# Graph convolution on one Trainium2 core: 30 of the first hop's additions of adjacency tiles made by loads that add in SBUF, with another order of products

## The chip, the core and the metric

The kernel runs on one core of a Trainium2 chip. Its engines run side by side, each through its own queue in order, and meet at semaphores: TensorE (PE) multiplies, VectorE (DVE), ScalarE (ACT) and GpSimd (POOL) work elementwise, SyncE (SP) issues transfers. ACT and POOL can issue transfers too. GpSimd can't reach PSUM. The metric is device time of the program in microseconds, less is better. The kernel before takes 972.18 us, the median of 3 runs (970.66 to 973.86).

## The reference

`x` is 8 x 2048 x 128, `adj` 2048 x 2048, float32. The adjacency is passed twice, so the two chains of propagations are one, and the weights of equal powers can be added.

```python
h = jnp.maximum(_layernorm(x, axis=-1), 0.0)
# _chebyshev: xs[k] = adj^(k+1) @ h, k = 0, 1, 2, by einsum('ij,bjc->bic')
parts = [h[..., None], _chebyshev(adj, h, 3), _chebyshev(adj, h, 3)]
y = jnp.einsum('bnik,iok->bno', jnp.concatenate(parts, axis=3), weight)
return x + y
```

## The kernel before, in words

The result is computed as nested sums: four projections of h by the weights first (in the chip's first 112 us or so), then three hops. Each hop multiplies the adjacency A by the running state and adds the next projection to it. The state lies in `u_blocks`, in 8 blocks of 4 rows of 128x512.

A hop is a product of block matrices (A in 4x4 blocks of 512, the state in 4x2 blocks), and it is done with 26 block products instead of 32: PRODUCTS lists, for each, the signed blocks of A that are summed for its left side, the signed blocks of the state that are summed for its right side, and the blocks of the next state to which the result is added or from which it is subtracted. One product is two steps (halves h = 0, 1), so a hop has 52 steps and the kernel 156. This text numbers steps and products of the first hop from 0: product r is steps 2r and 2r+1. A step is 24 matmuls of 128x128 by 128x512: four right rows, two results, and three matmuls for each, since each operand is split in a high and a low part (`a_hi`, `a_lo`; `r_ring`).

What is done for a product besides the matmuls:
- Left sums, in the first hop alone. 128x1024 tiles of A are loaded from `panels` to slots (a_raw holds five; spare blocks of u_blocks hold more; A_SLOT says which slot each load takes). LEFTS lists for each product its loads, each with the events that free the slot again, its additions with the events that each waits for, and the tile to split. GPSIMD_ADDS and VECTOR_ADDS say where in the two engines' queues each addition stands: GpSimd's by the number k of the right row before which it is done (k = 4r to 4r+3 belong to product r), VectorE's by five places in each step. `(24, 1)` is the second addition of step 24. The finished sums are stored to `a_sums` by ScalarE's queue, and the later hops load them.
- Splitting the tile: for step t ScalarE copies it to PSUM (`ps_left`, drawn as ps_proj, L854) and rounds it into `a_hi` (L857) once step t-2 is through, that is when step t-1 begins; VectorE subtracts for `a_lo` (L984).
- Right sums on GpSimd (`add_right`, L717), one or two additions for each of four rows; ScalarE then copies to PSUM and rounds (L891, L894), VectorE subtracts (`right_lo`, L999). For products 5 and 7 of the first hop (R_BY_VECTOR) VectorE adds them in PSUM (L993).
- `gather` (L1021) on VectorE adds each result from PSUM to its target blocks. Where consecutive products share targets, PSUM goes on accumulating.

VectorE's queue in step t is: gather of the last step's second result, left_lo for step t+1, gather of this step's first result, then right_lo of two rows for the next product; its left additions stand between these. Each engine's queue is in order, so a waiting instruction holds all that is behind it. SyncE's queue holds the loads in step order, each behind the wait for its slot; the blocks of the next projection are loaded to u_blocks from the same queue (Y_LOADS, and Y_PLAN in the later hops) once nothing reads the old block.

Of the kernel before, what the change touches and what calls it, by code (L numbers as in the profile page):

```python
# [53 lines left out]
SP = 2  # L54
STEPS = TOTAL * SP
BLOCKS = [31, 41, 42, 32, 21, 22, 12, 11]

# [45 lines left out]

    (((23, (("split", 8), ("added", 9, 0))),),
     (),
     ((8, 23), ("landed", 8, 23))),

    (((32, (("split", 9),)),),
     (((9, 32), (9, 32), (8, 23), -1, (("landed", 9, 32), ("landed", 8, 23))),),
     ((9, 32), ("added", 9, 0))),  # L110

    (((32, (("split", 10),)),),
     (),
     ((10, 32), ("landed", 10, 32))),
# [16 lines left out]
    (((44, (("split", 14),)), (43, (("added", 14, 0),)), (41, (("added", 14, 2), ("added", 15, 1), ("split", 17)))),  # L131
     (((14, 44), (14, 44), (14, 43), -1, (("landed", 14, 44), ("landed", 14, 43))),
      ((14, 44), (14, 44), (12, 24), -1, (("added", 14, 0), ("added", 12, 0))),
      ((14, 44), (14, 44), (14, 41), -1, (("added", 14, 1), ("landed", 14, 41)))),
     ((14, 44), ("added", 14, 2))),

    (((42, (("added", 15, 0), ("split", 16))),),
     (((12, 24), (15, 42), (12, 24), -1, (("landed", 15, 42), ("added", 12, 3), ("split", 13), ("added", 14, 1))),
      ((12, 24), (12, 24), (14, 41), -1, (("added", 15, 0), ("landed", 14, 41)))),
# [20 lines left out]
    (((13, (("split", 20),)),),  # L160
     (),
     ((20, 13), ("landed", 20, 13))),

    (((21, (("split", 23),)), (41, (("added", 21, 0),)), (14, (("split", 21),))),
     (((21, 21), (21, 21), (21, 41), 1, (("landed", 21, 21), ("landed", 21, 41))),
      ((21, 14), (21, 21), (21, 14), -1, (("added", 21, 0), ("landed", 21, 14)))),
     ((21, 14), ("added", 21, 1))),

    (((11, (("split", 22),)), (13, (("added", 22, 0),))),
     (((22, 11), (22, 11), (22, 13), 1, (("landed", 22, 11), ("landed", 22, 13))),  # L170
# [918 lines left out]
```

## Time and profile before

| what | before |
|---|---|
| time, median of 3 runs | 972.18 us (970.66 to 973.86) |
| time of the profiled execution | 973.39 us |
| its span | 971.6 us |
| PE busy | 961.0 us (99%) |
| DVE, ACT, POOL busy | 780.7, 630.3, 613.1 us |
| granted TensorE clock, mean | 0.998 |

The span is the time from the first to the last instruction; the execution took 1.8 us more. PE busy is nearly the span, so what is left to gain or lose at a given number of matmuls is the time in which PE waits and the time in which its clock is low. "Idle before" an instruction is written in brackets with what ended it. A row with xN in the timeline merges N instructions in a row. The granted clock is given as a share of the full one, which is 2.4 GHz; the lower level, 1.2 GHz, is half of it.

### The profile page before, as it was taken

The numbers are of one execution on the slowest core, as the hardware profiler recorded it, in microseconds if no ns is written. First come the engines' busy times: TensorE is split into PE (matmuls) and PEld (weight loads), VectorE is DVE, ScalarE is ACT, GpSimd is POOL, SyncE is SP. The second block draws the span as 40 slices with busy tenths as digits, with TensorE's granted clock in tenths as the row PEclk, the third lists the DMA queues.
The fourth block names the chain that finished last, engine by engine and source line by source line (L and its number), as shares of the span: only waits on it lengthen the run. The fifth ranks groups of instructions, "written<-read, shape, count | busy, mean of one in ns | idle before, by whom it ended". The sixth has DMA issues, their size and how long they took to land.

```text
span 971.6 us, 13494 instructions
## 1 busy us (share of the span) xinstructions
PE 961.0 (99%) x4296; PEld 795.0 (82%) x4296; DVE 780.7 (80%) x1316; ACT 630.3 (65%) x1070; POOL 613.1 (63%) x415
## 2 busy tenths in 40 slices
PE   9999999999999999899999999999999999999998
PEld 7888888888788888788888888888888888888887
DVE  6889698868878887698678879888897778779875
ACT  6899887776777776555555556565656555555652
POOL 3335599989999987743466276767874573294340
PEclk9999999999999999999999999999999999999999
DMA  5999978847644787832234225556642324224433
GB/s 178 293 255 283 277 285 292 300 176 271 227 174 152 281 291 251 326 107 100 96 141 141 91 105 206 195 185 231 214 151 99 105 91 145 94 91 170 154 129 130
DMA packets 57879, 181.70 MB, mean 187 GB/s; under 512 B 5968, under 2 KB 5968, under 8 KB 55248
## 3 DMA queue, kind: packets, MB, share of 16 engines
q1 hardware_dynamic: 48592, 155.67, 47.6%
q10 hardware_dynamic: 9216, 25.17, 6.6%
q8 instruction: 34, 0.56, 0.2%
q14 instruction: 37, 0.30, 0.1%
HBM read 136.77 MB, written 44.04 MB: 186 GB/s over the span
## 4 chain that ended last, share of the span: by engine, by line
PE 93%; DMA 2%; POOL 2%; issue 1%; DVE 0%; ACT 0%; SPq 0%; POOLq 0%; DVEq 0%; ACTq 0%
PE ps_proj L794 27%; PE ps_proj L795 27%; PE ps_proj L796 27%; PE ps_proj L767 3%; PE ps_proj L769 3%; PE ps_proj L768 3%; DMA a_raw<-panels 2%; POOL a_raw L691 2%; PE ps_turn L750 1%; PE ps_proj L801 1%; DMA a_sums<-a_raw 1%; POOL u_blocks L691 1%; DVE a_lo L984 0%; POOL r_sum L717 0%; ACT a_hi L857 0%
## 5 line engine op out<-in xcount | busy, mean ns | idle before, releaser
L794 PE MATMUL ps_proj<-r_ring,a_hi 128*128 128x512 f32 x1248 | 486.6, 390 | 5.0 <-DVE a_lo L984 3.2
L795 PE MATMUL ps_proj<-r_ring,a_hi 128*128 128x512 f32 x1248 | 486.1, 389 | 0.0
L796 PE MATMUL ps_proj<-r_ring,a_lo 128*128 128x512 f32 x1248 | 486.0, 389 | 0.0
L1021 DVE TENSOR_TENSOR u_blocks<-u_blocks,ps_proj 128x512 f32<-128x512 f32 x468 | 307.2, 684 | 120.8 <-PE ps_proj L796 120.3
L857 ACT ACTIVATE a_hi<-a_raw 128x1024 fp32r<-128x1024 f32 x139 | 147.5, 1061 | 269.3 <-PE ps_proj L796 268.6
L717 POOL TENSOR_TENSOR r_sum<-u_blocks 128x512 f32<-128x512 f32 x172 | 235.7, 1389 | 107.7 <-ACT r_ring L894 107.1
L794 PEld LDWEIGHTS ps_proj<-r_ring,a_hi 128*128 128x128 f32 x1248 | 234.7, 188 | 55.1 <-DVE a_lo L984 3.6
L796 PEld LDWEIGHTS ps_proj<-r_ring,a_lo 128*128 128x128 f32 x1248 | 234.7, 188 | 48.7
L795 PEld LDWEIGHTS ps_proj<-r_ring,a_hi 128*128 128x128 f32 x1248 | 234.7, 188 | 48.5
L999 DVE TENSOR_TENSOR r_ring<-ps_turn,r_ring 128x512 fp32r<-128x512 f32 x308 | 197.7, 681 | 1.8 <-ACT r_ring L894 1.7
L984 DVE TENSOR_TENSOR a_lo<-a_raw,a_hi 128x1024 fp32r<-128x1024 f32 x105 | 139.1, 1325 | 21.9 <-ACT a_hi L857 21.9
L894 ACT ACTIVATE r_ring<-r_sum 128x512 fp32r<-128x512 f32 x244 | 150.3, 616 | 0.0
L891 ACT ACTIVATE ps_turn<-r_sum 128x512 f32<-128x512 f32 x240 | 139.6, 582 | 5.4 <-POOL r_sum L717 5.0
L717 POOL TENSOR_TENSOR r_sum<-r_sum,u_blocks 128x512 f32<-128x512 f32 x72 | 99.0, 1387 | 46.3 <-ACT r_ring L894 43.5
L717 POOL TENSOR_TENSOR r_sum<-u_blocks,r_sum 128x512 f32<-128x512 f32 x36 | 46.3, 1312 | 64.1 <-ACT r_ring L894 64.1
L691 POOL TENSOR_TENSOR a_raw<-a_raw 128x1024 f32<-128x1024 f32 x33 | 79.5, 2411 | 11.3 <-DMA a_raw<-panels 10.0
L984 DVE TENSOR_TENSOR a_lo<-ps_proj,a_hi 128x1024 fp32r<-128x1024 f32 x51 | 62.3, 1222 | 22.0 <-ACT a_hi L857 21.9
L725 POOL TENSOR_TENSOR u_blocks<-u_blocks,a_raw 128x512 f32<-128x512 f32 x32 | 45.2, 1417 | 28.6 <-DMA a_raw<-x_units 28.5
L685 POOL TENSOR_TENSOR r_sum<-r_sum,mean_var 128x512 f32<-128x512 f32 x24 | 27.7, 1155 | 46.4 <-DVE mean_var L943 44.3
L767 PE MATMUL ps_proj<-r_ring 128*128 128x512 f32 x128 | 52.9, 414 | 0.7 <-DVE r_ring L966 0.7
L835 ACT ACTIVATE a_raw<-ps_proj,rstd 128x256 f32<-128x256 f32 x96 | 46.7, 486 | 9.8 <-PE ps_proj L769 9.6
L769 PE MATMUL ps_proj<-r_ring 128*128 128x512 f32 x128 | 50.3, 393 | 0.0
(48 smaller groups left out, 587.6 us busy)
## 6 DMA issues: line engine op xcount, KB each, us to landing
a_raw<-panels SPq DMA_DIRECT2D x98, 512.0 KB, 3.5
a_raw<-a_sums SPq DMA_DIRECT2D x64, 512.0 KB, 3.3
y_spill<-a_raw SPq DMA_DIRECT2D x32, 512.0 KB, 4.4
u_blocks<-y_spill SPq DMA_DIRECT2D x16, 1024.0 KB, 7.0
u_blocks<-panels SPq DMA_DIRECT2D x30, 512.0 KB, 5.5
a_sums<-a_raw ACTq DMA_DIRECT2D x22, 512.0 KB, 5.0
a_raw<-x_units SPq DMA_DIRECT2D x32, 256.0 KB, 3.7
out<-u_blocks ACTq DMA_DIRECT2D x32, 256.0 KB, 2.3
```

Of the source, the lines that this page charges most:

```text
L691: nc.gpsimd.tensor_tensor(into, one, two, op).then_inc(a_added, 1)
L717: nc.gpsimd.tensor_tensor(into, first, second, ALU.add if sign > 0 else ALU.subtract).then_inc(r_added, 1)
L767: nc.tensor.matmul(bank, hi, v_lo, start=True, stop=False)
L794: nc.tensor.matmul(bank, hi, u_lo, start=j == 0 and not more, stop=False, skip_group_check=more)
L795: nc.tensor.matmul(bank, hi, u_hi, start=False, stop=False, skip_group_check=more)
L796: last = nc.tensor.matmul(bank, lo, u_hi, start=False, stop=j == QB - 1, skip_group_check=more)
L857: nc.scalar.activation(a_hi[:, t % 2, :], raw, ACT.Copy).then_inc(a_hi_ready, 1)
L891: nc.scalar.activation(ps_right[k % 2][:], right_side(k), ACT.Copy)
L894: nc.scalar.activation(r_ring[:, k % RING, 0, :], right_side(k), ACT.Copy).then_inc(r_hi_ready, 1)
L984: nc.vector.tensor_tensor(a_lo[:, t % 2, :], raw, a_hi[:, t % 2, :].bitcast(F32), ALU.subtract).then_inc(a_ready, 1)
L999: nc.vector.tensor_tensor(r_ring[:, k % RING, 1, :], raw, r_ring[:, k % RING, 0, :].bitcast(F32), ALU.subtract).then_inc(r_ready, 1)
L1021: last = nc.vector.tensor_tensor(to, to, ps_hop[e % QB], ALU.add if into[b] > 0 else ALU.subtract)
```

## The change

- 30 of the first hop's 66 left additions become loads issued from GpSimd's queue which add what they read from `panels` to the tile that is in SBUF already (`accum_op=ALU.add`). The added block is then not loaded to a slot of its own: 66 plain loads of A tiles instead of 88, and 30 adding ones. A block to be subtracted is now added by a load to the other subtracted block, and the sum of both subtracted by an engine. 22 additions stay with GpSimd (64 before), 14 go to VectorE (2 before).
- Each adding load waits, on GpSimd, for the tile's landing (or for the adding load before it on the same tile), and whoever needs the sum waits for one of eight new semaphores, `a_summed`.
- PRODUCTS has another order: products 8, 9, 10 are now 2, 3, 4; old 2 and 3 are 9 and 10; old 25 is 18, and old 18 and 19 are 24 and 25. Results are gathered to 37 targets in a hop instead of 39.
- R_BY_VECTOR is empty, so GpSimd makes 8 more right sums and VectorE 8 fewer. Block 12 instead of 22 is kept aside for the first hop; five first loads are issued early instead of four; the places of the projections' loads (Y_LOADS) move.

```diff
@@ products, of the order of which two places are shown @@
     ((43,), (31, 41), (31, 41)),
     ((43, -34), (32, 41), (42, -31)),
-    ((13, 31), (11, -32), (31, -12)),
-    ((31,), (32, -12), (-12, -32)),
+    ((23,), (21, 31), (21, 22, 31, 32)),
+    ((32, -23), (21, 31, -32), (22, 31, 32)),
...
-    ((11, 41, -12, -31), (12, -11), (12,)),
+    ((14,), (12, 22, 41), (11, 21, 42)),
+    ((22, 42, -12, -23), (21,), (21,)),
 ]
@@ LEFTS, product 12 @@
-    (((24, (("split", 15),)), (22, (("split", 12),)), (21, (("added", 12, 1),)), (32, (("added", 12, 2),))),
+    (((24, (("split", 15),)), (22, (("split", 12),)), (21, (("added", 12, 2),))),
      (((12, 24), (11, 14), (12, 24), -1, (("added", 11, 0), ("landed", 12, 24))),
-      ((12, 22), (12, 22), (12, 21), -1, (("landed", 12, 22), ("landed", 12, 21))),
-      ((12, 22), (12, 22), (12, 32), -1, (("added", 12, 1), ("landed", 12, 32))),
+      ((12, 21), None, 32, 1, (("landed", 12, 21),)),
+      ((12, 22), (12, 22), (12, 21), -1, (("landed", 12, 22), ("added", 12, 1))),
       ((12, 22), (12, 22), (12, 24), 1, (("added", 12, 2), ("added", 12, 0)))),
@@ where the additions stand @@
-    114: [(24, 3)], 118: [(25, 3)],
+    20: [(6, 0)], 25: [(7, 0)], 32: [(10, 2)], 36: [(11, 2)], 50: [(12, 2)], 55: [(13, 2)], 115: [(24, 2), (24, 3)],
+    118: [(25, 2), (25, 3)], 142: [(30, 1)], 150: [(31, 1)], 165: [(36, 2)], 170: [(37, 2)],
...
+    78: [(40, 0)], 81: [(40, 1)], 82: [(41, 0)],
+    88: [(41, 1), (42, 0), (42, 1), (43, 0)], 91: [(43, 1), (44, 0)], 92: [(45, 0)],
+    104: [(50, 0), (50, 1), (50, 2), (51, 0), (51, 1)], 108: [(51, 2)],
...
-R_BY_VECTOR = (5, 7)
+R_BY_VECTOR = ()
...
+BY_LOAD = [add for adds in GPSIMD_ADDS.values() for add in adds if LEFTS[add[0] // SP][1][add[1]][1] is None]
+GPSIMD_ORDER = [add for adds in GPSIMD_ADDS.values() for add in adds if add not in BY_LOAD]
...
+            if (t, i) in BY_LOAD:
+                j = BY_LOAD.index((t, i))
+                eng.wait_ge(a_summed[j % len(a_summed)], 16 * (j // len(a_summed) + 1))
...
             def add_left(t, i):
-                (into, one, two), op, events = left_parts(t, i)
+                (into, *parts), op, events = left_parts(t, i)
                 for event, h in events:
                     wait_left(pool, event, h)
-                nc.gpsimd.tensor_tensor(into, one, two, op).then_inc(a_added, 1)
+                if (t, i) in BY_LOAD:
+                    j, n = BY_LOAD.index((t, i)), len(a_summed)
+                    if j >= n:
+                        pool.wait_ge(a_summed[j % n], 16 * (j // n))
+                    pool.dma_start(into, parts[0], accum_op=ALU.add).then_inc(a_summed[j % n], 16)
+                else:
+                    nc.gpsimd.tensor_tensor(into, *parts, op).then_inc(a_added, 1)
```

Two places show how instructions stand now. The first is VectorE's queue from step 22 to step 24, before: L1021 is gather, L999 right_lo, L984 left_lo, and L974 a left addition ((24, 3), then (25, 3)).

```order
278 L999 TENSOR_TENSOR r_ring<-ps_turn,r_ring 128x512
279 L974 TENSOR_TENSOR u_blocks<-u_blocks 128x1024
280 L999 TENSOR_TENSOR r_ring<-ps_turn,r_ring 128x512
281 L1021 TENSOR_TENSOR u_blocks<-u_blocks,ps_proj 128x512 x2
282 L984 TENSOR_TENSOR a_lo<-ps_proj,a_hi 128x1024
283 L1021 TENSOR_TENSOR u_blocks<-u_blocks,ps_proj 128x512 x2
284 L974 TENSOR_TENSOR a_raw<-a_raw 128x1024
285 L999 TENSOR_TENSOR r_ring<-ps_turn,r_ring 128x512 x2
```

The same place after; the lines have moved by ten, so L984 is now a left addition ((24, 2), (24, 3), then (25, 2), (25, 3)), L994 left_lo, L1009 right_lo and L1031 gather.

```order
280 L1009 TENSOR_TENSOR r_ring<-ps_turn,r_ring 128x512
281 L984 TENSOR_TENSOR a_raw<-a_raw,u_blocks 128x1024
282 L984 TENSOR_TENSOR a_raw<-a_raw 128x1024
283 L1031 TENSOR_TENSOR u_blocks<-u_blocks,ps_proj 128x512 x2
284 L994 TENSOR_TENSOR a_lo<-ps_proj,a_hi 128x1024
285 L1031 TENSOR_TENSOR u_blocks<-u_blocks,ps_proj 128x512 x2
286 L984 TENSOR_TENSOR a_raw<-a_raw 128x1024
287 L984 TENSOR_TENSOR a_raw<-a_raw,u_blocks 128x1024
288 L1009 TENSOR_TENSOR r_ring<-ps_turn,r_ring 128x512 x2
```

Two additions now stand where one stood, twice: ahead of left_lo for step 24, and ahead of the right_lo of the last two rows that step 24 multiplies.

The second place is GpSimd's queue for the left sums of steps 42 to 45, before: L691 is a left addition, L717 a right one.

```order
106 L691 TENSOR_TENSOR a_raw<-a_raw,u_blocks 128x1024
107 L691 TENSOR_TENSOR u_blocks<-a_raw,u_blocks 128x1024
108 L691 TENSOR_TENSOR a_raw<-a_raw,u_blocks 128x1024
109 L691 TENSOR_TENSOR a_raw<-a_raw 128x1024
110 L691 TENSOR_TENSOR a_raw<-a_raw,u_blocks 128x1024
111 L691 TENSOR_TENSOR a_raw<-a_raw 128x1024 x2
```

After, for steps 40 to 45: L699 is an adding load, L701 a left addition, L727 a right one.

```order
100 L699 DMA u_blocks<-panels 128x1024
101 L727 TENSOR_TENSOR r_sum<-u_blocks 128x512 x3
102 L701 TENSOR_TENSOR u_blocks<-u_blocks 128x1024
103 L727 TENSOR_TENSOR r_sum<-u_blocks 128x512
104 L699 DMA a_raw<-panels 128x1024
105 L727 TENSOR_TENSOR r_sum<-u_blocks 128x512 x2
106 L701 TENSOR_TENSOR a_raw<-a_raw 128x1024
107 L699 DMA a_raw<-panels 128x1024
108 L701 TENSOR_TENSOR a_raw<-a_raw,u_blocks 128x1024
109 L699 DMA a_raw<-panels 128x1024
110 L727 TENSOR_TENSOR r_sum<-r_sum,u_blocks 128x512 x3
111 L701 TENSOR_TENSOR a_raw<-a_raw 128x1024
```

The sums of A that were made by one engine's additions in a row are now made in turns: each of the four additions L701 waits for the adding load L699 that stands ahead of it (rows 100, 104, 107, 109) to land.

## Rows read from the trace of the kernel before

**Rows 1.** The page: span, and busy time of each engine.

```profile
span 971.6 us, 13494 instructions
...
PE 961.0 (99%) x4296; PEld 795.0 (82%) x4296; DVE 780.7 (80%) x1316; ACT 630.3 (65%) x1070; POOL 613.1 (63%) x415
```

**Rows 2.** PE's waits, whole span: total us, times, longest.

```profile
PE ps_proj L794 <- DVE a_lo L984: 3.2, 1, 3.2
PE ps_proj L794 <- DVE r_ring L999: 1.9, 1, 1.9
```

**Rows 3.** Timeline of PE at the earlier wait: start, us, instruction, [idle before].

```profile
244.02 0.39 PE L796 MATMUL ps_proj<-r_ring,a_lo 128*128 128x512 f32 x1
246.29 0.50 PE L794 MATMUL ps_proj<-r_ring,a_hi 128*128 128x512 f32 x1 [1.88 <-DVE r_ring L999]
```

**Rows 4.** Timeline of PE at the later wait.

```profile
391.73 0.39 PE L796 MATMUL ps_proj<-r_ring,a_lo 128*128 128x512 f32 x1
395.27 0.80 PE L794 MATMUL ps_proj<-r_ring,a_hi 128*128 128x512 f32 x1 [3.15 <-DVE a_lo L984]
...
398.75 0.39 PE L796 MATMUL ps_proj<-r_ring,a_lo 128*128 128x512 f32 x1
```

**Rows 5.** Stretches: PE, PEld, DVE, ACT, POOL busy, clock, DMA share, GB/s.

```profile
116.00:240.00 124.00, 124.00 (x548) 102.37 (x547) 104.05 (x146) 94.05 (x139) 117.28 (x67) 1.00 0.74 264
240.00:250.00 10.00, 8.12 (x36) 6.41 (x35) 9.08 (x11) 6.48 (x12) 9.92 (x6) 1.00 0.76 284
388.00:402.00 14.00, 10.85 (x42) 8.52 (x41) 7.92 (x11) 7.22 (x11) 13.92 (x10) 0.88 0.64 241
```

**Rows 6.** The chain that ended last, ahead of the later wait: start, us, what.

```profile
382.24 4.68 DMA a_raw<-panels
...
389.54 2.39 POOL a_raw L691
```

**Rows 7.** Timeline of ACT: rounding of steps 22, 23 and 36.

```profile
226.77 1.06 ACT L857 ACTIVATE a_hi<-a_raw 128x1024 fp32r<-128x1024 f32 x1 [1.39 <-PE ps_proj L796]
...
232.21 1.06 ACT L857 ACTIVATE a_hi<-a_raw 128x1024 fp32r<-128x1024 f32 x1 [1.39 <-PE ps_proj L796]
...
305.11 1.07 ACT L857 ACTIVATE a_hi<-u_blocks 128x1024 fp32r<-128x1024 f32 x1 [1.39 <-PE ps_proj L796]
```

**Rows 8.** Timeline of DVE: the two left additions and the split of step 35.

```profile
236.80 1.22 DVE L974 TENSOR_TENSOR u_blocks<-u_blocks 128x1024 f32<-128x1024 f32 x1
...
243.34 2.29 DVE L974 TENSOR_TENSOR a_raw<-a_raw 128x1024 f32<-128x1024 f32 x1 [0.83 <-POOL a_raw L691]
245.56 1.27 DVE L999 TENSOR_TENSOR r_ring<-ps_turn,r_ring 128x512 fp32r<-128x512 f32 x2
...
300.77 1.23 DVE L984 TENSOR_TENSOR a_lo<-ps_proj,a_hi 128x1024 fp32r<-128x1024 f32 x1 [0.34 <-ACT a_hi L857]
```

**Rows 9.** Timeline of POOL, 243.5 to 246.5.

```profile
243.26 3.50 POOL L717 TENSOR_TENSOR r_sum<-u_blocks 128x512 f32<-128x512 f32 x2
```

**Rows 10.** Groups from 110 to 390: busy us, mean ns | idle before.

```profile
L1021 DVE TENSOR_TENSOR u_blocks<-u_blocks,ps_proj 128x512 f32<-128x512 f32 x152 | 99.6, 683 | 32.8 <-PE ps_proj L796 32.5
...
L717 POOL TENSOR_TENSOR r_sum<-u_blocks 128x512 f32<-128x512 f32 x48 | 62.2, 1320 | 2.5 <-ACT r_ring L894 2.4
...
L854 ACT ACTIVATE ps_proj<-a_raw 128x1024 f32<-128x1024 f32 x33 | 33.4, 1012 | 12.8 <-POOL a_raw L691 8.2 <-DVE a_raw L974 3.5 <-DVE a_lo L984 1.1
```

**Rows 11.** Stretch of the first hop, line L691 alone: POOL busy, clock, DMA.

```profile
110.00:390.00 280.00, 151.91 (x64) 1.00 0.69 247
```

**Rows 12.** Transfers from 113 to 392: KB, median us to landing; then u_blocks' loads alone.

```profile
a_raw<-panels SPq DMA_DIRECT2D x58, 512.0 KB, 4.6
u_blocks<-panels SPq DMA_DIRECT2D x27, 512.0 KB, 5.6
...
u_blocks<-y_spill SPq DMA_DIRECT2D x4, 1024.0 KB, 9.4
...
L618 SPq DMA_DIRECT2D u_blocks<-panels x27: 327/358/828, 113.7 to 341.9; - x27
...
DMA to landing us min/median/max: 3.1/6.1/12.8
```

More of the change, by code:

```diff
@@ L104 @@
-    (((23, (("split", 8), ("added", 9, 0))),),
-     (),
[L106 to L112, printed above, removed]
+    (((23, (("split", 2), ("added", 3, 0))),),
+     (),
+     ((2, 23), ("landed", 2, 23))),
+    (((32, (("split", 3),)),),
+     (((3, 32), (3, 32), (2, 23), -1, (("landed", 3, 32), ("landed", 2, 23))),),
+     ((3, 32), ("added", 3, 0))),
@@ new lines @@
+    (((32, (("split", 4),)),),
+     (),
+     ((4, 32), ("landed", 4, 32))),
+    (((23, (("split", 5),)), (31, (("added", 5, 2),))),
+     (((5, 23), None, 34, 1, (("landed", 5, 23),)), ((5, 31), None, 33, 1, (("landed", 5, 31),)),
+      ((5, 23), (5, 23), (5, 31), -1, (("added", 5, 0), ("added", 5, 1)))),
+     ((5, 23), ("added", 5, 2))),
+    (((13, (("split", 6),)), (33, (("added", 6, 2),))),
+     (((6, 13), None, 32, 1, (("landed", 6, 13),)), ((6, 13), None, 43, 1, (("added", 6, 0),)),
+      ((6, 13), (6, 13), (6, 33), -1, (("added", 6, 1), ("landed", 6, 33)))),
+     ((6, 13), ("added", 6, 2))),
@@ new lines @@
+    (((34, (("split", 7),)),),
+     (),
+     ((7, 34), ("landed", 7, 34))),
+    (((14, (("split", 8),)), (42, (("added", 8, 2),))),
+     (((8, 14), None, 44, 1, (("landed", 8, 14),)), ((8, 42), None, 34, 1, (("landed", 8, 42),)),
+      ((8, 14), (8, 14), (8, 42), -1, (("added", 8, 0), ("added", 8, 1)))),
+     ((8, 14), ("added", 8, 2))),
+    (((13, (("split", 9),)),),
+     (((9, 13), None, 31, 1, (("landed", 9, 13),)),),
+     ((9, 13), ("added", 9, 0))),
+    (((31, (("split", 10),)),),
@@ L160 @@
[L160 to L170, printed above, removed]
-      ((22, 11), (22, 11), (21, 21), -1, (("added", 22, 0), ("added", 21, 0)))),
-     ((22, 11), ("added", 22, 1))),
@@ new lines @@
+    (((11, (("split", 18),)), (12, (("added", 18, 2),))),
+     (((18, 11), None, 41, 1, (("landed", 18, 11),)), ((18, 12), None, 31, 1, (("landed", 18, 12),)),
+      ((18, 11), (18, 11), (18, 12), -1, (("added", 18, 0), ("added", 18, 1)))),
+     ((18, 11), ("added", 18, 2))),
+    (((13, (("split", 19),)),),
+     (),
+     ((19, 13), ("landed", 19, 13))),
+    (((21, (("split", 22),)), (14, (("split", 20),))),
+     (((20, 21), None, 41, 1, (("landed", 20, 21),)),
+      ((20, 14), (20, 21), (20, 14), -1, (("added", 20, 0), ("landed", 20, 14)))),
+     ((20, 14), ("added", 20, 1))),
@@ new lines @@
+    (((11, (("split", 21),)),),
+     (((21, 11), None, 13, 1, (("landed", 21, 11),)),
+      ((21, 11), (21, 11), (20, 21), -1, (("added", 21, 0), ("added", 20, 0)))),
+     ((21, 11), ("added", 21, 1))),
+    (((12, (("added", 22, 0), ("split", 23))),),
+     (((20, 21), (22, 12), (20, 21), -1, (("landed", 22, 12), ("added", 20, 1), ("added", 21, 1))),),
+     ((20, 21), ("added", 22, 0))),
+    ((),
+     (),
+     ((22, 12), ("landed", 22, 12))),
+    (((14, (("split", 24),)),),
+     (),
+     ((24, 14), ("landed", 24, 14))),
@@ L527, in left_parts @@
             (into, one, two, sign, events) = LEFTS[t // SP][1][i]
-            tiles = [a_tile(TILE[SP * r + h, b]) for r, b in (into, one, two)]
+            if one is None:
+                tiles = [a_tile(TILE[SP * into[0] + h, into[1]]), adj[((two // 10 - 1) * 4 + two % 10 - 1) * SP + h, :, :]]
+            else:
+                tiles = [a_tile(TILE[SP * r + h, b]) for r, b in (into, one, two)]
             return tiles, ALU.add if sign > 0 else ALU.subtract, [(event, h) for event in events]
@@ L623, in wait_tiles_gone @@
                     slot = RAW + 2 * (SPILLED + FREED).index(b) + half
-                    wait_tile_done(max(k for k in range(len(LOADED)) if A_SLOTS[k] == slot))
+                    tiles = [k for k in range(len(LOADED)) if A_SLOTS[k] == slot]
+                    if tiles:
+                        wait_tile_done(tiles[-1])
             def load_y(hop, b):
```

74 lines of the change are left out of this document (21 added, 53 removed), and 25 rows, old and new, of tables (A_SLOT, GPSIMD_ADDS, PRODUCTS).

## The prediction

> **What bounds the kernel now.** I read the page first. The span is 971.6 us and PE is busy for 961.0 of it [rows 1], so only PE's waits and its clock can give anything. PE's waits over the whole span come second: in the hops there are two, 3.2 and 1.9 us [rows 2], both in the first hop. The timeline gives the true price of each. At the earlier one the matmul due at 244.25 (244.02 plus the pitch of 0.227 that 24 matmuls have in a step of 5.44 us, from the start of step 21 at 226.77 to that of step 22 at 232.21 [rows 7]) starts at 246.29 [rows 3]: 2.04 us lost, and the clock of that stretch stays 1.00 [rows 5]. At the later one it is 395.27 against 391.96, 3.31 us, and then eight matmuls take 3.48 us (395.27 to 398.75) instead of 1.81: 1.67 more [rows 4], in a stretch whose mean clock is 0.88 [rows 5]. In all 7.0 us. Everything else about this change happens under a PE that never waits, so the new kernel lies at 971.6 - 7.0 = 964.6 us of span plus its own waits.
>
> Why those two waits? At 243 VectorE stands in a left addition, (25, 3), that takes 2.29 us, and only then, at 245.56, does the right_lo of which PE needs the result [rows 8]. At 392 it is a chain: a tile's load of 4.68 us, then GpSimd's additions, the last 2.39 us at 389.54 [rows 6]. GpSimd is busy for 117.3 of 124 us from 116 to 240 [rows 5], with 64 left additions of 2.4 us in the hop [rows 11].
>
> **The change part by part.**
>
> GpSimd. 42 additions go: 151.9 x 42/64 = 100 us. Eight right sums come, 8 x 1.32 = 10.6 us [rows 10]. The 30 adding loads hold it for an unknown time: no transfer of GpSimd's is in the trace. From below, 0.33 us, as SyncE's issue [rows 12]; from above 2.4 us, the addition it replaces. I take 1.2. So GpSimd has some 53 us less to do (17 to 80), and its work as such bounds nothing. What can bound are its waits, since an adding load waits for a landing in GpSimd's queue, with the right sums behind it.
>
> VectorE. 12 additions more, 14.6 us at 1.22 [rows 8]; less eight right sums and eight gathers (two targets fewer, four rows) at about 0.68 [rows 10], 10.9 us. Plus 4 us over 280: small as a sum, but not where it stands.
>
> *Step 24.* The second row of order for VectorE shows two additions where one stood, twice. I walk it with durations of before. The first stood at 236.80; the pair now comes after the other right_lo, at 237.4, and ends at 239.8 (2 x 1.2). ScalarE's copy (1.01 [rows 10]) and rounding (1.06 [rows 7]) end at 241.9, left_lo at 243.1 (1.23), just when step 24 begins (232.21 + 2 x 5.44 = 243.09). The gather takes 1.3, the second pair 2.4, so right_lo starts at 246.8 instead of 245.56, and PE, which went on 0.73 us after it, at 247.5 instead of 246.29. The wait grows from 2.04 to 3.2 us with no collision at all. A collision: before, the addition of 243.34 took 2.29 instead of 1.22, beside two of GpSimd's right sums, which took 3.50 instead of 2 x 1.3 [rows 8, 9, 10]: each waited for the other, 1.07 us for VectorE. Now step 28's addition on GpSimd, (28, 1), comes when its adding load has landed; that one is issued when its tile has, at about 238.7 by my count, and with G = 6 lands at 244.7, in the middle of the second pair. I take one collision at the measured 1.07: 4.3 us lost. That is above the 3.31 after which the clock fell, so 1.67 more: 5.9 us.
>
> In the Trainium skill, page "SBUF — State Buffer", section "Who interferes with whom", a VectorE instruction with two inputs in SBUF and a GpSimd one that reads SBUF exclude each other for the whole instruction. Rows 8 and 9 agree. By that rule a left addition on GpSimd could cost VectorE up to its own 2.4 us, which is a rival below.
>
> *The adding loads' chains.* Let G be the time from issue to landing of an adding load. Unknown; from below 3.1 us, from above 12.8, the fastest and slowest plain load to u_blocks. The nearest rows are their medians, 5.6 and 4.6 [rows 12]; I take 5.6 + 0.33 = 6.0. The longest chain is the second place in the order: tile (40) can be loaded once step 35 is split, at 302.0 [rows 8], lands at 307.6, and then come four G, four additions of 2.4 and a right sum of 1.3, one after the other: step 43's sum is ready at 307.6 + 10.9 + 4G = 318.5 + 4G. It is wanted 3.3 us (copy, rounding, left_lo) before step 43, which begins at 305.11 + 8 x 5.44 = 348.6 [rows 7]: by 345.3. So G up to 6.7 is hidden, and beyond it each us costs 4. The wait at step 24 moves both ends alike. The last product, in which the second old wait lay: its adding loads begin when GpSimd is through with product 24's right sums, by my count at 367, two us into step 46, and then come two issues of 1.2, two G and two additions, so step 51's sum is ready at 374.2 + 2G, against 305.11 + 16 x 5.44 - 3.3 = 388.9: hidden up to G = 7.3. So with G = 6 the wait of 3.31 + 1.67 is gone, and nothing late comes in its place: both sums are then 2.7 us ahead of their time.
>
> *The rest at nothing.* The other 18 additions' places in the queues have 3 us or more; the adding load for VectorE's addition (37, 2) lands about a us after VectorE comes to it, and VectorE has that much to spare before left_lo. Eight more transfers (96 for 88) find a DMA share of 0.69 [rows 11]. Block 41's reload for the second hop is issued when product 24's right rows are through, four steps (22 us) before it is needed, and such loads take 9.4 us [rows 12]. The gathers saved in the later hops (16) are under PE.
>
> *Sum.* Span 971.6 - 7.0 + 5.9 = 970.5. The profiled execution took 1.8 us more than its span and was 1.2 us above the median of the runs shown, so 971.1 us.
>
> **The rivals.**
>
> *Faster: the pair is early enough.* No collision and no fall of the clock, 3.2 us lost in all: 968.4 us. For it: GpSimd is mostly waiting for landings now, and the first addition of before, at 236.80, met none. Against it: 3.2 is as near as nothing to the 3.31 that lost the clock, and with it the time is 970.1.
>
> *Slower: the adding loads are slow.* One mechanism, at steps 40 to 43: G over 6.7. At G = 8 step 43 waits 4 x 1.3 = 5.2 us, with a clock fall 6.9, and step 51 1.4: 979.4 us. It decides from 6.7 at step 43; at 10 it is 13.2 + 5.4 + 1.7, some 991. For it: each adding load must also read what is in SBUF. If each counts twice, 30 + 8 transfers of 0.52 MB more in 280 us are 71 GB/s on top of 247 [rows 11]. Against: the plain a_raw loads need 4.6, and the share is 0.69, not 1. The Trainium skill speaks on both sides: "Collectives: The Full Stack", section "The bandwidth ceiling: the fold count and why AG ≠ RS ≠ AR", has an add during a transfer at half the rate of a copy, since two sources are read; "DMA: Bandwidth & Descriptors", section "Anatomy of one DMA — SWDGE (gpsimd) path", gives 2.0 us plus bytes over 436e3 for GpSimd's transfers, an estimate of 3.2 us for 512 KB, by which this rival is out. No row here shows either.
>
> *Slower by a little: VectorE's pair is blocked twice.* Both additions of the second pair wait for a whole GpSimd addition: 4.8 instead of 1.07, so 974.9 us. For it, the lock seen in rows 8 and 9; against it, GpSimd would have to be in two additions just then, and the second waits for the first's sum only.
>
> *The change does not do what it says*, that is, the loads don't relieve GpSimd because issuing costs as much as adding (2.4 us each): still 17 us less work in the hop, and G grows by 1: the second rival's threshold.
>
> **How the numbers follow.** My forecast 0.35 (971.1, own range 969.5 to 973); the faster rival 0.27; slow adding loads 0.28; blocked twice 0.10, half of it inside 0.3%. Within 0.3% of 972.2, which is 969.3 to 975.1 and about what can be told from no change here, is then 0.40; faster 0.27; slower 0.33. The range goes from 966.5 (most of the step 24 wait gone too) to 984 (G of about 9): below it lies little, since the floor is 965.2, above it the slowest loads.
>
> **What would show it.** PE's waits: one at step 24, near 244 to 248, on r_ring, of 3 to 5 us, with a clock below 1 behind it; none near 392. The issues of L699: G from issue to landing, 6.0 by me; the time GpSimd is held. (28, 1) beside VectorE's second pair, one of them long. GpSimd's busy time near 613 - 90 us. I am wrong if PE waits at steps 43 or 51, if it waits at a place that I put at nothing, or if the wait at step 24 is not there.

## The result, and the profile after

The changed kernel takes 999.01 us (median of 4 runs, 992.25 to 1002.99) against 972.2 us: ratio 1.0266, 95% interval 1.0215 to 1.0318. It is 2.7% slower. The prediction said 971.1 us with a range of 966.5 to 984, and was wrong. The profiled execution took 995.57 us. Its page, in the rows that answer to [rows 1]:

```profile
span 993.4 us, 13440 instructions
...
PE 970.6 (98%) x4296; PEld 798.8 (80%) x4296; DVE 779.9 (79%) x1296; ACT 629.9 (63%) x1070; POOL 551.2 (55%) x411
...
q1 hardware_dynamic: 45424, 144.13, 42.9%
q0 software_dynamic: 4320, 15.73, 8.6%
```

GpSimd has 62 us less to do, as wanted, and the span is 21.8 us longer. The last two rows (packets, MB, share of the 16 DMA engines) are the plain loads of SyncE's queue and the 30 adding loads of GpSimd's.

PE's waits in the hops, beside [rows 2] (total, times, longest): where there were one wait of 3.2 us and one of 1.9, there are ten by these rows (the table below has one more, of 0.1 to 0.3 us idle).

```profile
PE ps_proj L804 <- DVE a_lo L994: 14.5, 9, 3.1
PE ps_proj L804 <- DVE r_ring L1009: 2.5, 1, 2.5
```

I went through PE's timeline with the measure of the prediction: how much later than one pitch (0.227 us) after its forerunner a matmul starts ("late"), and how much longer than the pitch the matmuls behind it then need ("slow").

| PE goes on at | idle | late | slow after it | in the prediction |
|---|---|---|---|---|
| 139.23 | 0.26 | 0.4 | 0.1 | put at nothing |
| 157.04 | 1.20 | 1.4 | 0.1 | put at nothing |
| 181.43 | 2.33 | 2.5 | 1.7 | put at nothing |
| 213.58 | 3.06 | 3.2 | 3.0 | put at nothing |
| 222.86 | 0.67 | 0.8 | 0.1 | put at nothing |
| 255.97, 260.16 | 0.18, 2.52 | 3.0 | 1.8 | step 24: 4.3 + 1.67 |
| 359.73, 361.52, 368.45 | 1.10, 0.14, 2.52 | 4.3 | 1.9 | steps 40 to 43: hidden |
| 417.05 | 3.15 | 3.3 | 1.7 | step 51: hidden |

With 0.3 us at the hop's start this is 29.6 us. The same measure gives 7.4 us in the kernel before. The difference of 22.2, less 0.8 us by which the first hop now begins earlier, is the span's 21.8 within 0.4 us. So nothing is lost elsewhere. The stretches confirm it (columns as in [rows 5]); behind 420 us PE loses 2.9 of 573 us at full clock:

```profile
110.00:420.00 310.00, 292.83 (x1239) 237.59 (x1238) 233.86 (x316) 212.76 (x316) 206.90 (x151) 0.97 0.81 244
...
420.00:993.00 573.00, 570.14 (x2513) 471.66 (x2512) 455.50 (x608) 322.53 (x513) 302.48 (x218) 1.00 0.41 144
```

All but two (260.16, and the 0.14 us idle at 361.52) end with left_lo (`a_lo`). What is late ahead of it differs. Up the stream of those at 213, 222, 360, 368 and 417 stand these (engine and tile that waited, releaser, total, times, longest):

```profile
POOL a_raw L701 <- DMA a_raw<-panels: 31.6, 6, 9.2
...
ACT ps_proj L864 <- POOL a_raw L701: 27.8, 6, 7.5
...
POOL a_raw L699 <- DMA a_raw<-panels: 19.6, 4, 8.8
```

ScalarE waits for the addition L701, which waits for a landing (at 222 for the adding load itself). At 157.04 and 181.43 it is VectorE's queue: its left additions (11, 2) and (13, 2) waited 3.43 and 5.04 us for an adding load of steps 11 and 13, and left_lo for steps 8 and 12 stood behind them. The second:

```profile
178.42 1.22 DVE L984 TENSOR_TENSOR a_raw<-a_raw 128x1024 f32<-128x1024 f32 x1 [5.04 <-DMA a_raw<-panels]
...
180.16 1.22 DVE L994 TENSOR_TENSOR a_lo<-ps_proj,a_hi 128x1024 fp32r<-128x1024 f32 x1
```

Before the small one at 139.23 VectorE's addition (6, 0) took 3.25 us instead of 1.22, beside right sums of GpSimd's; nothing waited for a landing there. The adding loads L699 themselves, in place of the issue and landing rows of [rows 12]:

```profile
L699 POOL DMA_DIRECT2D a_raw<-panels x21: 853/874/1521, 147.7 to 402.6; - x21
L699 POOL DMA_DIRECT2D u_blocks<-panels x9: 865/877/1215, 131.1 to 324.4; - x9
...
DMA to landing us min/median/max: 5.3/8.1/11.5
```

G, the time from issue to landing, is 8.1 us in the median where the prediction took 6.0. And here is how that G becomes PE's time at 213.58 and 222.86, on the chain that ended last, from 182 to 222 us (start, us, what; the pieces between are left out):

```profile
182.11 9.71 DMA a_raw<-panels
...
194.30 0.86 POOL a_raw L699
...
197.39 10.31 DMA a_raw<-panels
...
210.17 9.35 DMA a_raw<-panels
...
220.50 1.05 ACT a_hi L867
221.58 1.24 DVE a_lo L994
```

Three adding loads of some 10 us in 38 us, one after the other, with GpSimd's additions and right sums between them: those of steps 16, 17 and 18. This is the same pattern as at steps 40 to 43, the sums of several steps hanging on one row of G's, and it stands in the part of the kernel that I hadn't walked.

### The profile page after: what moved, and what is told of

Same layout as the page of the kernel before. It is cut to its first block, busy times and chain, and to the rows that moved or that the text cites. A ratio compares the mean times of both kernels' runs of the same rounds, so it can differ in the third digit from the quotient of the medians.

```text
span 993.4 us, 13440 instructions
## 1 busy us (share of the span) xinstructions
PE 970.6 (98%) x4296; PEld 798.8 (80%) x4296; DVE 779.9 (79%) x1296; ACT 629.9 (63%) x1070; POOL 551.2 (55%) x411
## 3 DMA queue, kind: packets, MB, share of 16 engines
q0 software_dynamic: 4320, 15.73, 8.6%
## 4 chain that ended last, share of the span: by engine, by line
PE 75%; issue 9%; DMA 7%; POOL 7%; ACT 1%; DVE 1%; POOLq 0%; SPq 0%; ACTq 0%; DVEq 0%
PE ps_proj L804 22%; PE ps_proj L806 22%; PE ps_proj L805 22%; DMA a_raw<-panels 6%; POOL r_sum L727 5%; PE ps_proj L777 3%; PE ps_proj L779 3%; PE ps_proj L778 3%; DMA u_blocks<-panels 1%; PE ps_turn L760 1%; POOL a_raw L699 1%; POOL a_raw L701 1%; DMA u_blocks<-weight 0%; POOL u_blocks L701 0%; ACT a_hi L867 0%
## 5 line engine op out<-in xcount | busy, mean ns | idle before, releaser
L1031 DVE TENSOR_TENSOR u_blocks<-u_blocks,ps_proj 128x512 f32<-128x512 f32 x444 | 292.7, 684 | 117.7 <-PE ps_proj L806 117.2
L727 POOL TENSOR_TENSOR r_sum<-u_blocks 128x512 f32<-128x512 f32 x180 | 243.7, 1411 | 125.9 <-ACT r_ring L904 125.5
L1009 DVE TENSOR_TENSOR r_ring<-ps_turn,r_ring 128x512 fp32r<-128x512 f32 x308 | 197.3, 681 | 1.0 <-ACT r_ring L904 1.0
L994 DVE TENSOR_TENSOR a_lo<-a_raw,a_hi 128x1024 fp32r<-128x1024 f32 x105 | 142.4, 1356 | 23.2 <-ACT a_hi L867 23.2
L904 ACT ACTIVATE r_ring<-r_sum 128x512 fp32r<-128x512 f32 x252 | 155.1, 616 | 0.0
L901 ACT ACTIVATE ps_turn<-r_sum 128x512 f32<-128x512 f32 x248 | 144.2, 581 | 2.2 <-POOL r_sum L727 2.0
L727 POOL TENSOR_TENSOR r_sum<-r_sum,u_blocks 128x512 f32<-128x512 f32 x72 | 101.8, 1437 | 31.9 <-ACT r_ring L904 29.1
L994 DVE TENSOR_TENSOR a_lo<-ps_proj,a_hi 128x1024 fp32r<-128x1024 f32 x51 | 62.3, 1221 | 38.7 <-ACT a_hi L867 38.5
L727 POOL TENSOR_TENSOR r_sum<-u_blocks,r_sum 128x512 f32<-128x512 f32 x36 | 49.0, 1390 | 60.6 <-ACT r_ring L904 60.6
L864 ACT ACTIVATE ps_proj<-a_raw 128x1024 f32<-128x1024 f32 x35 | 35.6, 1018 | 54.6 <-POOL a_raw L701 27.8
L735 POOL TENSOR_TENSOR u_blocks<-u_blocks,a_raw 128x512 f32<-128x512 f32 x32 | 51.9, 1628 | 30.8 <-DMA a_raw<-x_units 30.8
```

The source lines that it names most:

```text
L727: nc.gpsimd.tensor_tensor(into, first, second, ALU.add if sign > 0 else ALU.subtract).then_inc(r_added, 1)
L901: nc.scalar.activation(ps_right[k % 2][:], right_side(k), ACT.Copy)
L904: nc.scalar.activation(r_ring[:, k % RING, 0, :], right_side(k), ACT.Copy).then_inc(r_hi_ready, 1)
L994: nc.vector.tensor_tensor(a_lo[:, t % 2, :], raw, a_hi[:, t % 2, :].bitcast(F32), ALU.subtract).then_inc(a_ready, 1)
L1009: nc.vector.tensor_tensor(r_ring[:, k % RING, 1, :], raw, r_ring[:, k % RING, 0, :].bitcast(F32), ALU.subtract).then_inc(r_ready, 1)
L1031: last = nc.vector.tensor_tensor(to, to, ps_hop[e % QB], ALU.add if into[b] > 0 else ALU.subtract)
```

## The experiments

**An adding load by itself.** A kernel of its own: nothing but loads, GpSimd's one after the other, each behind the landing of the last; then adding ones two at a time; last, adding ones beside a stream of plain loads, four of these in flight. No part of the reference is computed.

```diff
+for kind, cols in [("pool", 1024), ("add", 1024), ("add", 512), ("add", 64)]:
+    ... op = {} if kind == "pool" else {"accum_op": ALU.add}
+    pool.dma_start(tile[:, 0, 0:cols], panels[i % 32, :, 0:cols], **op)
+# beside it, on SyncE: other[i % 4] loaded 40 times, 4 in flight
```

> A kernel of its own that computes nothing of the reference. 8 plain loads of 512 KB by SyncE one after the other, then by GpSimd, each waited for: 8 plain, 8 adding of 512 KB, 8 adding of 256 KB, 8 adding of 32 KB, 8 pairs of adding loads of 512 KB, and 8 adding loads beside a stream of plain ones (four in flight) from SyncE. In the changed kernel an adding load took 8.1 us in the median. Theory 'the add itself' (the engines spend 1.84 times as long on a byte): about 3.2 plain by SyncE, 3.5 plain by GpSimd, 5.2 adding, and the 256 KB one about 1.3 less; 8 or so beside the stream. Theory 'GpSimd's issue' : plain by GpSimd is as slow as adding, 5 or more both. Theory 'crowded engines alone': adding when alone is near plain, below 4.2, and only the part beside the stream is at 8.

The page's rows for its issues (KB, median us to landing):

```profile
tile<-panels POOLq DMA_DIRECT2D x40, 512.0 KB, 5.4
other<-panels SPq DMA_DIRECT2D x40, 512.0 KB, 7.5
...
tile<-panels SPq DMA_DIRECT2D x8, 512.0 KB, 3.3
tile<-panels POOLq DMA_DIRECT2D x8, 256.0 KB, 3.8
tile<-panels POOLq DMA_DIRECT2D x8, 32.0 KB, 2.4
```

The x40 of the first row mix plain and adding ones: apart, from the timeline, a plain load of GpSimd's lands after 3.5 us, an adding one alone after 5.1 to 5.5 us, the second of a pair after 7.4, and one beside the plain stream after 8.1 to 8.8. The wait for that last kind, ahead of the next issue:

```profile
232.26 0.86 POOL L60 DMA_DIRECT2D tile<-panels  x1 [8.19 <-DMA tile<-panels]
240.83 0.87 POOL L60 DMA_DIRECT2D tile<-panels  x1 [7.71 <-DMA tile<-panels]
```

So the addition costs 2 us with nothing beside it, and 3 more come from traffic. The kernel's 8.1 is the value beside traffic.

**The same loads, not adding.** The 30 loads overwrite the tile; the sums are another.

```diff
-pool.dma_start(into, parts[0], accum_op=ALU.add).then_inc(a_summed[j % n], 16)
+pool.dma_start(into, parts[0]).then_inc(a_summed[j % n], 16)
```

> The 30 loads stay in GpSimd's queue with all their waits but don't add: they overwrite the tile (so the left sums are other sums). Theory 'the add itself': their landing falls from 8.1 to about 5 us, PE's waits nearly vanish, 970 to 976 us. Theory 'GpSimd's issue': 7 us or more and 990 to 1003 us.

971.86 us in 10 runs, ratio 1.0002 (0.999 to 1.0015): all 27 us are gone, with every transfer, byte, wait and place in the queues kept.

```profile
L699 POOL DMA_DIRECT2D a_raw<-panels x21: 530/570/570, 149.0 to 384.6; - x21
...
DMA to landing us min/median/max: 3.8/5.7/9.0
...
q0 software_dynamic: 4320, 15.73, 4.9%
```

Same packets and bytes, 4.9% of 974.4 us against 8.6% of 993.4: 47.7 and 85.4 us of all 16 engines, a factor of 1.8. G is 5.7, and GpSimd is held 0.57 us instead of 0.87. This is the main experiment: only the adding differs. It also gives back the size that I had assumed, since my 6.0 was taken from plain loads. The time is then near my 971.1, but my account isn't complete even so: in the profiled execution, the slowest of the ten (976.55), PE also waits at 206, 214 and 356 us, 4.8 us in all, at places that I had put at nothing or hidden. A median G of 5.7 still has single landings of up to 9.0.

**Half the columns added.** 256 KB in each adding load instead of 512; half of each sum is left out.

```diff
-pool.dma_start(into, parts[0], accum_op=ALU.add)
+pool.dma_start(into[:, 0:512], parts[0][:, 0:512], accum_op=ALU.add)
```

> Each adding load adds the first 512 of 1024 columns (the other half of each of the 30 terms is missing). Landing should fall from 8.1 to 5.5 to 6.5 us if half of it is the bytes. Theory 'landings in series': with G near 6 the time is near what I forecast for G = 6, 969 to 976 us, with the waits at steps 43 and 51 gone. If the cost is only the number of adding loads, it stays at 990 or more.

976.05 us, at the upper edge of what was expected, ratio 1.0050 (1.0028 to 1.0072), G 5.8 in the median. The number of adding loads and the time they hold GpSimd (0.88 us) are those of the changed kernel. So neither their number nor the issue makes most of the loss: it is the time of their bytes. At G = 5.8 PE loses 1.4 us near 292 and 0.9 near 212, the rest at step 24; at 8.1 it loses at ten places. The thresholds of 6.7 and 7.3 that the prediction worked out lie between.

**No adding loads, and GpSimd adding instead.** First the 30 left out, each reader waiting for the plain load under the sum; then 30 additions of the tile to itself on GpSimd in their places. Both give other sums.

```diff
+if (t, i) in BY_LOAD:   # first kernel, in add_left
+    return
...
+BY_LOAD = []            # second kernel: the tile is added to itself by GpSimd
```

> The 30 adding loads are left out (so 30 terms are missing from the sums); who waited for one waits for what it waited for. Theory 'landings in series': the order of products by itself is good, 966 to 970 us, what is left being the wait at step 24 behind VectorE's pair. Theory 'the order and VectorE's additions cost': 980 us or more.

> In place of each of the 30 adding loads GpSimd adds the tile to itself (30 terms are wrong, 15.7 MB not loaded): 2.4 us of GpSimd's time instead of 0.9 and a landing of 8. Theory 'landings in series': no wait but the one at step 24, 967 to 973 us, although GpSimd works 45 us more. Theory 'GpSimd must be relieved': at least the old waits, 972 us and more.

974.38 us, ratio 1.0022 (1.0012 to 1.0031), and 976.85 us, 1.0045 (1.0031 to 1.0059). I had expected less of both. Without any adding load the new order alone is no faster than the kernel before: it has lost the later of the two old waits, but the earlier one, at step 24, has grown from 2.0 us late to 4.9 late and 2.6 slow, at 249.26. VectorE and then GpSimd there:

```profile
243.90 1.43 DVE L980 TENSOR_TENSOR a_raw<-a_raw 128x1024 f32<-128x1024 f32 x1
245.36 3.25 DVE L980 TENSOR_TENSOR a_raw<-a_raw,u_blocks 128x1024 f32<-128x1024 f32 x1
248.53 1.27 DVE L1005 TENSOR_TENSOR r_ring<-ps_turn,r_ring 128x512 fp32r<-128x512 f32 x2
```

```profile
244.44 3.08 POOL L697 TENSOR_TENSOR u_blocks<-u_blocks,a_raw 128x1024 f32<-128x1024 f32 x1 [0.20 <-DMA a_raw<-panels]
247.60 3.24 POOL L697 TENSOR_TENSOR u_blocks<-u_blocks 128x1024 f32<-128x1024 f32 x1
```

An addition on VectorE of 1.22 us takes 3.25 while GpSimd adds too, and GpSimd's 2.4 becomes 3.1 or 3.2: the prediction's rival "blocked twice" is real, with 2.2 us for the pair where it had 4.8, but here, where GpSimd isn't kept waiting. In the changed kernel its additions come later, and the pair meets none (below).

**VectorE's second pair moved behind the right_lo**, in the kernel without adding loads and in the changed kernel.

```diff
-    118: [(25, 2), (25, 3)],
+    120: [(25, 2), (25, 3)],
```

> The kernel whose 30 adding loads are left out (974.4 us), with VectorE's second pair at place 120 instead of 118. Output is another. Theory (all that this kernel lost was the pair, run beside two additions of GpSimd, ahead of the right_lo of step 24): 7.5 us go, 967 us (966 to 969). Rival (the additions of GpSimd alone hold right_lo up): at most 2 us go, 972 to 974 us.

> The changed kernel with VectorE's second pair of additions, (25, 2) and (25, 3), at place 120 of its order instead of 118, behind the right_lo that step 24 waits for. Theory (the pair ahead of that right_lo makes the wait at step 24): 2.7 us of delay and 1.7 of slow clock go, 993 to 996 against the 999 of the changed kernel. Rival (at step 24 PE would next wait for the adding load of step 25 or 28): no gain, 998 to 1000.

My theory fell twice. Against the runs of before on their own chip, 1.0052 (1.0036 to 1.0069) and 1.0301 (1.0282 to 1.0319): nothing won, where 7.5 and 4.4 us were to go. The first, 975.43 us, is above both its theory and its rival; the second, 999.95, is what its rival said. In the kernel without adding loads step 24 is punctual, and step 25 isn't:

```profile
243.51 1.28 DVE L1005 TENSOR_TENSOR r_ring<-ps_turn,r_ring 128x512 fp32r<-128x512 f32 x2
244.71 2.89 DVE L980 TENSOR_TENSOR a_raw<-a_raw 128x1024 f32<-128x1024 f32 x1
247.64 3.27 DVE L980 TENSOR_TENSOR a_raw<-a_raw,u_blocks 128x1024 f32<-128x1024 f32 x1
...
252.98 1.23 DVE L990 TENSOR_TENSOR a_lo<-ps_proj,a_hi 128x1024 fp32r<-128x1024 f32 x1 [0.87 <-ACT a_hi L863]
```

The pair now ends at 250.9, then copy, rounding and left_lo, and PE goes on at 254.26, 5.8 us late. Step 25's left side hangs on the pair, step 24's right side on what stands behind it; with 6.2 us for the two beside GpSimd neither of these two places serves both. In the changed kernel the moved pair meets its own adding load instead: (25, 2) waits 3.44 us for a landing, and PE is 5.6 us late at 267.55.

**Only the early, only the late adding loads.** Those of steps before 24 (14), then those from 24 on (16); the others are left out, their readers waiting for the plain load.

```diff
+LEFT_OUT = [add for add in BY_LOAD if add[0] >= 24]   # the other kernel: < 24
+BY_LOAD = [add for add in BY_LOAD if add not in LEFT_OUT]
```

> The changed kernel with the adding loads of steps before 24 alone (block rows 4 to 23 of GpSimd's table); the others are left out, and whoever waited for them waits for the plain load under them. Output is therefore another. Theory (each adding load lands late by its own cost, so the losses are where its reader is): the waits of the changed kernel between 139 and 223 us come back, some 13 us with the clock behind them, and the wait at step 24 of the kernel without any adding load, 7.5 us; those near 360, 368 and 417 us are gone. From the 964.6 us of span that a PE without waits would need: 985 us of span, 987 us (983 to 991). Rival (the loads are late because they crowd each other over the whole first hop): with half of them the early ones land sooner, the early waits are half as large, 975 to 981 us.

> The changed kernel with the adding loads of step 24 and later alone; those before are left out, and whoever waited for them waits for the plain load under them. Output is another. Theory: no wait before step 24; the waits at 260, 360, 368 and 417 us of the changed kernel stay, 15 us with the clock behind them, so 981 us (977 to 985). Rival (crowding over the whole hop): 972 to 976 us. Together with the kernel of the early half, the two losses add up to that of the changed kernel by the theory, and to less by the rival.

988.84 us, ratio 1.0191 (1.0171 to 1.0211), and 986.32, 1.0171 (1.0136 to 1.0206). The first is in the theory's range, the second 1.3 us above it, and both are far above the rival's. G tells the same. Early ones alone:

```profile
L706 POOL DMA_DIRECT2D a_raw<-panels x9: 862/877/1191, 148.1 to 214.6; - x9
...
DMA to landing us min/median/max: 5.2/8.9/11.3
```

With half as many, G is 8.9, and 8.0 in the other kernel: the adding loads are slow by themselves and beside the plain ones, not by crowding one another over the whole hop. Close neighbours are another matter, and these two kernels keep them: alone, the second of a pair took 7.4 us where the first took 5.2 to 5.4. But the two halves sum to more (1.7% and 1.5% over the kernel without, against 2.4% for all): step 24 is lost in both, 5.5 and 6.1 us, the early places lose 15.3 us where they lost 13.3, the late ones 15.3 where they lost 11.2. I read it so, without a run for it: while PE waits at one place, transfers and GpSimd go on, so an early wait pays part of a later one.

**Steps 40 to 43 alone taken out**: their adding loads became additions of GpSimd of the tile to itself, so those sums are others.

```diff
 BY_LOAD = [add for adds in GPSIMD_ADDS.values() for add in adds if LEFTS[add[0] // SP][1][add[1]][1] is None
+           and add[0] not in (40, 41, 42, 43)]
```

> Only the four adding loads of steps 40 to 43 are replaced by GpSimd additions of 2.4 us (a tile added to itself, four terms wrong); 26 stay. Theory 'landings in series': the waits before 360 and 368 (4.25 us of delay and 1.9 of slow clock in the changed kernel) vanish, the others stay: 6 us less, about 990 against 996 to 999. Rival 'traffic': they stay, since 26 adding loads still crowd the engines.

993.38 us, ratio 1.0213 (1.0178 to 1.0248), so some 5 us of 27 by the medians, though this interval and the changed kernel's overlap. The waits near 360 and 368 are gone, that near 417 stays. Where in the early part the rest is lost differs between the two profiles; here PE is late by 4.2 us at 143, 3.8 at 222 and 7.1 at 265.5, where the changed kernel's profile has 0.4, 0.8 and 2.7; the waits at 157 and 181 are absent. The 4.2 at 143 is no landing. It is VectorE's addition (6, 0), with left_lo behind it; first in the changed kernel, then here:

```profile
133.60 3.25 DVE L984 TENSOR_TENSOR a_raw<-a_raw,u_blocks 128x1024 f32<-128x1024 f32 x1
```

```profile
133.61 7.05 DVE L987 TENSOR_TENSOR a_raw<-a_raw,u_blocks 128x1024 f32<-128x1024 f32 x1
```

Both stand beside GpSimd's right sums. Such a block by chance, and landings of 5 to 11 us, vary from execution to execution, and they are likely, though not shown, to be why this kernel's time spreads over 11 us.

**The two old waits taken out of the kernel before.** The last product's two tiles go to free slots instead of waiting for one that is still read (and a load of the next projection goes four places later, so as not to be in the way); then VectorE's (25, 3) goes behind the right_lo as well. Nothing is left out.

```diff
-    10, 11, 0, 12, 4, 12, 3, 0, 4, 1, 2, 3, 1, 2, 3, 0,
+    10, 11, 0, 12, 4, 12, 3, 0, 4, 9, 10, 3, 1, 2, 3, 0,
-Y_LOADS = {... 48: (1, 42), 50: (1, 32), ...}
+Y_LOADS = {... 50: (1, 32), 52: (1, 42), ...}
@@ in the second kernel also @@
-    114: [(24, 3)], 118: [(25, 3)],
+    114: [(24, 3)], 120: [(25, 3)],
```

> The kernel before, with two tiles of step 50 (blocks 41 and 12) loaded to the two spare slots in block 42, which are idle from step 43 on, and block 42's reload for the second hop put behind the loads of step 51. If the second wait of before (3.31 us and 1.68 of slow clock at 392 to 399) comes from the slots of the last product, it vanishes: 967 to 968.5 us. If GpSimd's own work there is the bound, 971 to 972.

> v1_slots, and VectorE's addition (25, 3) moved from ahead of the right_lo of step 24's last two rows to the start of step 24. The wait of 2.04 us at 246 becomes one of 0.5 to 1 us before step 25 (left_lo is then the late one): 966 to 967.5 us. If the addition only hands its delay on, no change against v1_slots.

968.41 us, ratio 0.9964 (0.9949 to 0.9979), and 966.45 us, 0.9944 (0.9925 to 0.9963). The second is 0.6% faster than the kernel before. Its first hop:

```profile
110.00:390.00 280.00, 279.72 (x1232) 230.95 (x1232) 226.53 (x316) 210.32 (x313) 262.99 (x151) 1.00 0.70 248
```

PE is busy for 279.72 of 280 us, with GpSimd busy for 263: the floor of 964.6 us for the span is nearly met (965.4). So GpSimd's load, which the change took away, didn't have to go: PE's waits vanish while it stays. One addition, unlike the pair, fits between the two things that wait for it: its 1.79 us at 243.95 and left_lo at 247.82 leave PE 0.28 us idle at 249.10.

## Why the prediction was wrong

**The mis-sized term: G.** The nearest rows were medians of plain loads, and with 0.33 for the issue they gave 6.0. For a plain load in this place that was right (5.7). For an adding one it was 2.1 us short: I bounded G by 3.1 and 12.8, but chose as if the addition were free.

**The step that failed: "the rest at nothing".** 13.3 of the 22.2 us came before step 24 (8.3 late, 5.0 slow), among the 18 additions said to "have 3 us or more". I held one place against one G. They were lost in three ways:

- 7.1 us at 213 and 222, where G counts once per link, links of some 10 us in a row, just as I had counted four at steps 40 to 43. A margin of 3 us holds three links only up to 1 us each above the assumed 6.0.
- 5.7 us at 157 and 181, where an addition on VectorE waits for its adding load and left_lo, for an earlier step than the addition's, waits behind it. The adding load of (11, 2) took 10.5 us; the two of (13, 2), in turn, 11.5 and 8.1. I had looked at this way for (37, 2) alone: there VectorE waited 2.46 us, not about one, and it cost PE nothing.
- 0.5 us at 139, where VectorE's addition was held up beside GpSimd's right sums, which I had priced at step 24 alone.

**The transfers' share.** I read 0.69, a mean over 280 us. Cut into pieces, before the change, then after it:

```profile
110.00:185.00 75.00, 75.00 (x331) 61.80 (x330) 62.68 (x90) 58.86 (x90) 69.78 (x37) 1.00 0.85 297
```

```profile
110.00:185.00 75.00, 71.16 (x305) 57.51 (x304) 60.76 (x81) 55.16 (x84) 44.52 (x37) 0.98 0.94 272
...
211.00:220.00 9.00, 6.42 (x16) 5.02 (x17) 3.61 (x5) 3.81 (x7) 6.08 (x7) 0.62 1.00 266
```

0.94 at fewer bytes a second than 0.85 before, and 1.00 at 213. There was little room just where half of the new loads stand. In the rival I weighed "each counts twice" against the mean and let it go; it was nearly the case (1.8 to 1.9 times, below).

**Steps 40 to 43 and 51: mechanism and formula right, G wrong.** The four landings there took 7.8, 9.2, 6.6 and 6.4 us from their issue to the addition behind each (the first is below), 30.0 in all; 318.5 + 30.0 against 345.3 is 3.2 us late, and PE was 4.3 us late at three matmuls.

```profile
324.41 0.88 POOL L699 DMA_DIRECT2D u_blocks<-panels  x1 [3.79 <-DMA u_blocks<-panels]
...
332.22 2.42 POOL L701 TENSOR_TENSOR u_blocks<-u_blocks 128x1024 f32<-128x1024 f32 x1 [2.71 <-DMA u_blocks<-panels]
```

For the last product two G's of 10.2 and 8.6 give 374.2 + 18.8 = 393.0 against 388.9, 4.1 late; measured 3.3:

```profile
389.31 10.23 DMA a_raw<-panels
...
402.62 8.57 DMA a_raw<-panels
411.35 2.37 POOL a_raw L701
```

**Step 24: the place right, the sum a little high.** 3.0 + 1.8 us against 4.3 + 1.67. The collision that I counted didn't come, since the adding load for (28, 1) landed at 262.7 only, after the pair:

```profile
257.03 1.22 DVE L984 TENSOR_TENSOR a_raw<-a_raw 128x1024 f32<-128x1024 f32 x1
258.28 1.23 DVE L984 TENSOR_TENSOR a_raw<-a_raw,u_blocks 128x1024 f32<-128x1024 f32 x1
259.42 1.28 DVE L1009 TENSOR_TENSOR r_ring<-ps_turn,r_ring 128x512 fp32r<-128x512 f32 x2
```

The slow clock came all the same, after 2.52 us idle, where I had taken 3.31 late as the point from which it falls. So the delay was over by the 1.07 of the collision, and the 1.67 was right by luck: what was to bring it about didn't happen.

**The rivals.** "The adding loads are slow" was what happened, at 0.28 not the likeliest; its price at G = 8 (979.4 us) held nothing before step 24, where most was lost. "The pair is blocked twice" happened where GpSimd was not held up by landings, so not in this kernel. "Faster" needed G below 6.7. "Doesn't do what it says" is out: an issue holds GpSimd for 0.87 us, not 2.4 (I took 1.2).

**GpSimd and VectorE.** 53 us less for GpSimd by the sum, 62 measured; the "613 - 90" under what would show it contradicted that sum, since it left the issues out, which the page counts as busy. VectorE: 4 us more in the first hop predicted; it was busy for 231.4 us from 110 to 400 before and for 233.9 from 110 to 420 after, 2.5 more.

**The two rules.** An adding load took 1.8 times the engine time of the same plain load; that is near the half rate which "Collectives: The Full Stack", section "The bandwidth ceiling: the fold count and why AG ≠ RS ≠ AR", in the Trainium skill gives for an add in transfer, and this rule should have raised G. By the other, in the Trainium skill's "DMA: Bandwidth & Descriptors", section "Anatomy of one DMA — SWDGE (gpsimd) path", I had an estimate of 3.2 us for 512 KB: a plain load of GpSimd's measured 3.5 alone, an adding one 5.1 to 5.5 alone and 8.1 in the kernel, so for the adding ones it misled.

**What stays open.** Why one and the same addition of VectorE's is held for 3.25 us in one profile and 7.05 in another, beside the same work of GpSimd's, and why G spreads from 5.3 to 11.5 us.

## What to carry to other kernels

Bound a new kind of transfer by what it does, not by its plain neighbours (the adding load took 1.8 times the engine time), and read the DMA share where the new transfers stand, not as a mean. Where a result passes through several transfers in turn, multiply an error of G by the number of links, at every place and not only at the longest. Where an engine with a queue in order waits for such a transfer, look at what stands behind the waiting instruction, for that is late too. And relieving an engine that is 90% busy gains nothing unless PE waits for it: the two waits of the kernel before went with two slots and one place in an order.

## What the runs showed of the hardware

- A load that adds in SBUF took 2.4 us for 32 KB, 3.8 for 256 KB, 5.1 to 5.5 for 512 KB, alone; a plain one from GpSimd 3.5 for 512 KB. Beside four plain loads in flight it took 8.1 to 8.8, and as the second of two adding ones 7.2 to 7.6. In the first hop it cost 27.6% of 310 us for 15.73 MB, 5.4 us of all 16 engines for a MB, while SyncE's plain loads cost 39.2% for 42.88 MB, 2.8: 1.9 times.

```profile
q1 hardware_dynamic: 11048, 42.88, 39.2%
q0 software_dynamic: 4320, 15.73, 27.6%
```

- An issue with an addition held GpSimd for 0.87 us, a plain one for 0.53 to 0.57.
- The clock: in the changed kernel each idle time of PE of 2.33 us or more (2.33, 2.52, 2.52, 3.06, 3.15) was followed by slow matmuls, which cost 1.7 us, once 3.0; none of 1.20 us or less was. In between the length alone doesn't tell: 2.00 us idle were followed by 1.6 us of it (second pair moved, at 181.65), 2.19 by none (late adding loads alone, at 314.26). At 213.58 thirteen matmuls took 0.43 instead of 0.227 us each, at a granted clock of 0.62 from 211 to 220, which is between the levels of 1.2 and 2.4 GHz, as the stretch has both. In the kernel before, 1.88 us idle cost no clock [rows 3].
- Additions of VectorE and GpSimd of 1.22 and 2.4 us side by side took up to 3.27 and 3.24 us in the rows above, each held by the other. Beside right sums of GpSimd's one of VectorE's took 3.25, in another kernel 7.05.
